# Sixteen chunks a batch turned in blocks in place of fourteen, and their reads placed by buffer instead of always nine chunks ahead

## The diff under test

Two more chunks of each batch, except the last, are turned in blocks (18, 21, 37, 41, 45 and 48 come in; 20, 38, 42 and 46 go out). The reads of these chunks are issued beside the chunk that is 12 before the one read, or three before the last use of the buffer, whichever is later; in the last batch nine ahead, as before.

```diff
-READ_LEAD = 9
+READ_LEAD, FREE_LEAD, LAST_READ_LEAD = 12, 3, 9
-TURNED = (2, 6, 8, 10, 12, 14, 16, 20, 25, 29, 33, 38, 42, 46)
+TURNED = (2, 6, 8, 10, 12, 14, 16, 18, 21, 25, 29, 33, 37, 41, 45, 48)
...
+        def read_beside(n):
+            if n >= first_last:
+                return by_blocks[n] - LAST_READ_LEAD
+            return max(by_blocks[n] - READ_LEAD, by_blocks[n - RAWS] - FREE_LEAD if n >= RAWS else 0)
+
+        reads = [read_beside(n) for n in range(len(by_blocks))]
+        assert reads == sorted(reads)
...
                 load_ahead(b, a)
-                if w + READ_LEAD in block_number:
-                    read_blocks(w + READ_LEAD)
+                for n, beside in enumerate(reads):
+                    if beside == w:
+                        read_blocks(by_blocks[n])
```

## What the kernel has to compute

```python
def conv(X, pattern, Wq, bq, Wk, bk):          # X: (8, 200, 288, 128)
    pat_k = pattern @ Wk.T + bk                # (128, 128)
    qry = einsum('bnld,ed->bnle', X, Wq) + bq
    weight = softmax(einsum('kd,bnld->bnlk', pat_k, qry) / sqrt(128), axis=3)
    return einsum('bnlk,kd->bnld', weight, pattern)

def gn(v, G=32, eps=1e-5):                     # mean and variance per batch and group
    g = v.reshape(8, 200, 288, 32, 4)
    m = mean(g, axis=(1, 2, 4)); s = var(g, axis=(1, 2, 4))
    return ((g - m) / sqrt(s + eps)).reshape(v.shape)

x + conv(gn(x), pattern, Wq, bq, Wk, bk)
```

## The kernel as it stood

| | before |
|---|---|
| median of 3 runs | 2384.44 us |
| profiled execution, its own time | 2383.38 us |
| its span in the trace | 2381.1 us |
| TensorE busy | 2301.0 us (97%) |
| VectorE busy | 2158.5 us (91%) |
| ScalarE busy | 2174.8 us (91%) |
| GpSimd busy | 1227.1 us (52%) |
| chain that ended last | TensorE 95%, VectorE 2%, DMA 2% |
| DMA | 736.87 MB, mean 309 GB/s; 583584 of 727841 packets under 512 B |

### One profiled run, no edit

The page is one execution under the profiler, slowest core; times in us unless marked ns, Lnnn a source line. Parts: engine busy times, 40 slices in busy tenths (PEclk is TensorE's granted clock), DMA queues, the critical chain, the costliest instruction groups (busy, mean ns, idle before and its releaser), DMA issues.

```text
span 2381.1 us, 71836 instructions
## 1 busy us (share of the span) xinstructions
PE 2301.0 (97%) x20608; PEld 2290.6 (96%) x20608; DVE 2158.5 (91%) x11324; ACT 2174.8 (91%) x6835; POOL 1227.1 (52%) x1240
## 2 busy tenths in 40 slices
PE   0699999999999999999999999999999999999999
PEld 0599999999999999999999999999999999999999
DVE  6899998999989998999989999899998999988887
ACT  0499999999999999999999999999999999999998
POOL 0155555555555555555555555555555555555555
PEclk9999999999999999999999999999999999999999
DMA  9899999999999999999999999999999999798997
GB/s 385 313 308 326 324 343 299 289 321 352 336 289 304 336 327 333 283 332 302 352 332 269 324 331 332 313 286 346 324 328 302 304 327 340 235 243 214 275 286 214
DMA packets 727841, 736.87 MB, mean 309 GB/s; under 512 B 583584, under 2 KB 584096, under 8 KB 727456
## 3 DMA queue, kind: packets, MB, share of 16 engines
q1 hardware_dynamic: 668992, 496.12, 70.9%
q10 hardware_dynamic: 58464, 236.15, 25.6%
HBM read 496.24 MB, written 235.93 MB: 307 GB/s over the span
## 4 chain that ended last, share of the span: by engine, by line
PE 95%; DVE 2%; DMA 2%; SPq 0%; issue 0%; POOL 0%; ACT 0%; DVEq 0%; ACTq 0%
PE mix_ps L689 34%; PE logit_ps L673 34%; PE turn_ps L682 16%; PE xT_ps L653 11%; DVE stats L464 2%; DMA slab<-in_x_dram 2%; SPq L253 0%; PE logit_ps L632 0%; DVE shift_sb L515 0%; PE logit_ps L639 0%; PE logit_ps L626 0%; ACT y_sb L397 0%; POOL spread L351 0%; POOL dev L349 0%; DVE shift_sb L524 0%
## 5 line engine op out<-in xcount | busy, mean ns | idle before, releaser
L375 POOL TENSOR_TENSOR x_sb<-x_sb,y_sb 128x384 f32<-128x384 f32 x959 | 962.3, 1004 | 836.2 <-ACT y_sb L397 835.9
L397 ACT ACTIVATE y_sb<-mix_ps,rsum 128x128 f32<-128x128 f32 x3597 | 1057.0, 369 | 69.1 <-DVE rsum L531 42.8
L515 DVE CUSTOM_DVE_ANT_0 shift_sb<-logit_ps,bias_sb 128x128 f32<-128x128 f32 x3600 | 895.7, 299 | 172.9 <-PE logit_ps L673 164.2
L689 PE MATMUL mix_ps<-pat_aug,prob_sb 128*128 128x129 f32 x7200 | 1002.2, 275 | 0.9 <-ACT prob_sb L410 0.8
L689 PEld LDWEIGHTS mix_ps<-pat_aug,prob_sb 128*128 128x128 f32 x7200 | 898.2, 192 | 2.1 <-ACT y_sb L397 1.2
L673 PE MATMUL logit_ps<-M_sb,xT_sb 128*128 128x128 f32 x4842 | 672.9, 275 | 0.0
L464 DVE BATCH_NORM_STATS2 stats<-slab 128x6 f32<-128x360 f32 x1280 | 652.4, 520 | 5.2 <-DMA slab<-in_x_dram 5.2
L410 ACT ACTIVATE prob_sb<-turn_ps 128x384 f32<-128x384 f32 x1200 | 607.9, 507 | 1.6 <-PE turn_ps L682 1.4
L673 PEld LDWEIGHTS logit_ps<-M_sb,xT_sb 128*128 128x128 f32 x4842 | 604.4, 192 | 0.0
L682 PE MATMUL turn_ps<-ident,shift_sb 128*128 128x128 f32 x3600 | 589.1, 273 | 0.0
L404 ACT ACTIVATE shift_sb<-shift_sb,low_sb 128x128 f32<-128x128 f32 x1200 | 484.9, 404 | 12.6 <-DVE low_sb L515 12.6
(11 more groups left out here) (58 smaller groups left out, 582.7 us busy)
## 6 DMA issues: line engine op xcount, KB each, us to landing
slab<-in_x_dram SPq DMA_DIRECT2D x400, 576.0 KB, 8.2
x_sb<-in_x_dram SPq DMA_DIRECT2D x320, 576.0 KB, 6.6
out_dram<-x_sb ACTq DMA_DIRECT2D x319, 576.0 KB, 6.0
raw_sb<-in_x_dram SPq DMA_DIRECT2D x368, 144.0 KB, 6.8
out_dram<-slab ACTq DMA_DIRECT2D x80, 576.0 KB, 4.8
slab<-in_x_dram SPq DMA_DIRECT2D x116, 144.0 KB, 5.8
out_dram<-x_sb ACTq DMA_DIRECT2D x1, 384.0 KB, 2.3
out_dram<-x_sb ACTq DMA_DIRECT2D x1, 192.0 KB, 2.5
```

The source lines that it names most:

```text
L375: pool.tensor_tensor(group_columns(g), group_columns(g), y_sb[:, g % DOUBLE, :], ALU.add).then_inc(added, 1)
L397: last = act.activation(tile(y_sb, g % DOUBLE, t), tile(mix_ps, g % BANKS, t, C, W1), ACT.Copy, scale=rsum[:, g % RING, t:t + 1])
L515: last = dve.tensor_tensor_reduce(tile(shift_sb, g % RING, t), tile(logit_ps, g % BANKS, t), bias_sb[:, :], 1.0, HIGHEST, ALU.add, ALU.min ...
L689: last = pe.matmul(tile(mix_ps, g % BANKS, t, W1, W1), tile(prob_sb, g % DOUBLE, t), pat_aug[:, :], start=True, stop=True)
```

## Timing with the edit

Slower: a run takes 1.8% more time than it did.

| | before | after |
|---|---|---|
| median of 4 runs | 2385.61 us | 2428.2 us |
| lowest to highest | 2382.15 to 2387.37 us | 2427.05 to 2428.9 us |
| span of the profiled execution | 2381.1 us | 2426.9 us |

The ratio is 1.0182, with a 95% interval of 1.017 to 1.0195. The saving on TensorE is there: its instructions fall from 20608 to 20482, which is 126 fewer. The page of the kernel after shows what was added, the DMA packets under 512 B (583584 before) and a chain that leaves TensorE for the SyncE queue and the DMA. In the lines PE is TensorE, PEld its weight load, DVE VectorE, ACT ScalarE, POOL GpSimd, and SPq the queue of SyncE.

What follows compares the result with a forecast made beforehand. The prediction took TensorE to bound the kernel where the change acts: from 2385.6 us, 14.0 us of transposes saved, less 2 us for late VectorE steps, gave 2373 us, with a range of 2367 to 2395.

Steps and rivals of the forecast that it cites:

- TensorE bounds the kernel, and 126 transposes at 0.111 us are worth 14.0 us: TensorE, busy for all of a 290 us stretch: 126 fewer transposes of x save 14.0 us, all on the path.
- VectorE takes 42 further block transposes for about 2 us: VectorE: 42 block transposes of 0.601 us, 3.6 us a batch against about 20 us of gaps; late steps cost 2 us.
- about 95% busy: VectorE's busy share, forecast to rise from 93% to about 95% with the added block transposes.
- Loads run several chunks ahead and should absorb a burst.: DMA loads: issued several chunks ahead, they should absorb a burst of transfers; no size given.
- A DMA share of 0.99 is partly queueing, and the queue's wait for stores shows room.: DMA: share as high at 263 GB/s as at 352; queue waits 369.7 us in 1140 us for stores to free buffers.
- The queue's wait for free buffers at the block reads: Queue at block reads: reading three chunks before the buffer is free shortens its 28.8 us wait in four batches, off the path.
- The named way to lose, a DMA that is simply full, at about 2435 us.: DMA: if 0.99 is real occupancy, 16 block reads need 293 us a batch, some 50 us more; chance of slower 0.21.

## Afterwards

### Why the prediction was wrong

The forecast was 2373 us (2367 to 2395), faster; measured were 2428.2 us against 2385.6.

The main cause: the changed kernel puts a block read (a chunk read in 32x32 blocks, in runs of 128 bytes), whose four DMAs held SyncE's in-order queue for 18 us at the stall looked at closely, ahead of the last pieces of the last slab of the next batch, from which VectorE takes statistics. That is the load with the shortest lead. VectorE then waits for that slab once in each of seven batches, 44.7 us in all, where it waited 1.1 us before, and TensorE stops behind it. With only those pieces issued sooner, beside three chunks in place of five, no wait for a slab was left and the kernel took 2384.6 us.

- **TensorE bounds the kernel, and 126 transposes at 0.111 us are worth 14.0 us.** This was right. TensorE issued 126 instructions fewer, and with both obstacles out of the way (the last slab sooner, and two chunks a batch read in rows instead of blocks, which leaves out the placing of their blocks) the kernel took 2372.7 us, 10.7 us less than the 2383.35 us of the kernel before beside it, with 4.4 us of waits for loads left.
- **VectorE takes 42 further block transposes for about 2 us.** Right in kind: they cost 601 ns each as before, and the 2372.7 us were measured with all of them. VectorE was forecast to be about 95% busy, but the forecast's own 3.6 us on 269.13 of 290 us make 94%, and in that run it was busy for 271.73 of 290 us (93.7%). The 2 us were not measured apart.
- **"Loads run several chunks ahead and should absorb a burst."** This is the step that failed. It was said of all loads, where the load with the shortest lead decides. The last piece of the last slab goes out once chunk 31 is stored: by the code that store is issued at step 102, and such a store takes 6.0 us in the median of the kernel before, some three steps. The piece is needed at step 110, so about five steps of 1.9 us, or 10 us, are left for its issue and landing when the queue is on time. One block read of 18 us in front of it is longer than that.
- **A DMA share of 0.99 is partly queueing, and the queue's wait for stores shows room.** The queue's wait for stores, 369.7 us in 1140 us, was its slack, and it was read as a sign of room. The change used most of it (110.4 us left), and with the last slab's pieces sooner 13.1 us were left. The share of the DMA told nothing: 0.99 before, 0.99 to 1.01 after in the steady stretches. The queue's wait for free buffers at the block reads, which was forecast to shorten, stayed at 28.2 us after 28.8, and no part of the loss was traced to it.
- **The named way to lose, a DMA that is simply full, at about 2435 us.** Its time was close by luck; its mechanism was mostly not the one at work. It priced a block read at 4.9 us by giving it all the time that whole transfers leave, and its own terms don't give that: 285 less 214 us leaves 5.1 us for each of 14 reads, and two more of them in each of seven batches 71 us, or about 2456 us. The price itself was not measured. By the busy share of the DMA engines, the 14 added block reads put 1718 us in place of 1688 on the queue that SyncE feeds, about 2.1 us each; with the same 14 read in 4608-byte rows it was 1689 us, so the share is a rough guide only. With the same bytes and packets and only the last slab sooner, 43.6 us of the loss were gone; what the small packets cost beyond that is the step from 2384.6 to 2372.7 us, about 12 us. The Trainium skill, in the section Specifications of DMA: Bandwidth & Descriptors, puts the least transfer for line rate at 512 B. The 12 us that 14 chunks in rows gave back, with the same bytes, agree with that in direction.

Neither half of the change does the whole harm alone. Sixteen chunks with every read nine ahead took 2391.8 us, 7.4 us over the kernel before, or about 21 us over the time with the 14.0 us saved; fourteen chunks with the new places took 2388.0 us, 3.6 us over it. Why the pair costs more than both is argued and not shown. By the code, from chunk 9 on, five block reads stand ahead of the last piece before, six in each of the halves, and seven in the changed kernel; but the count hangs on where it starts, and from chunk 12 on it is four before and five in the other three. When chunks 18 and 41 were read in rows, both ahead of the last slab, the kernel took 2389.5 us; with 18 and 45, of which 45 stands behind it, 2405.0 us.

Each stall costs more than its length. TensorE was idle for 42 us between 200 and 2100 us, but its instructions fell short by 61 us of work: at one stall the mean granted clock was 0.90 in the 20 us with 7.1 us of idle time and 0.93 in the next 20 us, so some of this work ran at the lower of its two levels, 1.2 GHz in place of 2.4.

It stays open what holds a block read in the issue for 18 us, the rate of the DMA engines or the room in the queue; no run here separates the two.

### What to carry to other kernels

Before more is put into an in-order queue, take the load with the shortest time from issue to use and count what stands ahead of it there; a slack in the mean doesn't protect it. The time for which the queue waits for buffers is its cushion: here it shrank from 369.7 to 110.4 us as the queue fell behind, while the DMA share stayed where it was. A queue that is behind need not cost much, if no load with a short lead stands behind its long issues: with 13.1 us of that wait left, but the last slab's pieces sooner, the kernel was 43.6 us faster. Two halves of a change that each cost little can be dear together, so both are to be measured apart and together.

### What the runs showed of the hardware

- The DMA share reads alike whatever is left: in 20-us stretches around one stall it stood at 0.97 to 1.04 with 291 to 347 GB/s, and it was 0.99 in the kernel before, which had room for its loads.
- Issuing the four DMAs of one block read took 16 to 18 us in the queue that was behind, in the 90 us ahead of a stall; in the kernel before it took 4.1 to 11.1 us between 200 and 2100 us. The first line below the list is one of before, at the same part of a batch. The same four DMAs in 4608-byte rows were issued in 1.9 to 3.5 us where two chunks a batch were read in rows and the last slab's pieces issued sooner.
- A stall of 7 us brought some microseconds at the lower clock. In the other lines below, TensorE has stood idle since about 1475 us, the granted clock falls to 0.50 at 1480 us, the work begins again at about 1482 us, and the clock is back at 1.00 from 1488 us. Over seven stalls the work lost beyond the idle time was about 19 us, 2.7 us each.

```profile
1402.34 9.63 SPq L315 DMA_DIRECT2D raw_sb<-in_x_dram  x4
...
1474.00:1476.00 2.00, 1.10 (x10) 0.91 (x8) 0.00 (x0) 0.08 (x1) 0.48 (x1) 1.00 0.92 293
1476.00:1478.00 2.00, 0.00 (x0) 0.00 (x0) 0.00 (x0) 0.00 (x0) 0.00 (x0) 1.00 1.00 403
1478.00:1480.00 2.00, 0.00 (x0) 0.00 (x0) 0.00 (x0) 0.00 (x0) 0.00 (x0) 0.99 1.03 424
1480.00:1482.00 2.00, 0.00 (x0) 0.00 (x0) 0.72 (x2) 0.00 (x0) 0.00 (x0) 0.50 1.02 419
1482.00:1484.00 2.00, 1.81 (x8) 1.81 (x9) 2.00 (x12) 1.68 (x6) 0.72 (x1) 0.50 1.04 426
1484.00:1486.00 2.00, 2.00 (x12) 2.00 (x11) 1.70 (x10) 1.09 (x4) 1.28 (x2) 0.50 1.07 355
1486.00:1488.00 2.00, 2.00 (x16) 2.00 (x16) 0.70 (x6) 1.49 (x6) 0.00 (x0) 0.80 1.03 191
1488.00:1490.00 2.00, 2.00 (x20) 2.00 (x20) 2.00 (x11) 1.70 (x7) 1.01 (x1) 1.00 1.05 262
```
